# Expert matrices split once into high and low parts, the down product in three split terms, and a looser order of scatters

**Profile.** The page is one execution under the profiler, slowest core; times in us unless marked ns, Lnnn a source line. Parts: engine busy times, 40 slices in busy tenths (PEclk is TensorE's granted clock), DMA queues, the critical chain, the costliest instruction groups (busy, mean ns, idle before and its releaser), DMA issues.

```text
span 1192.9 us, 26092 instructions
## 1 busy us (share of the span) xinstructions
PE 1129.3 (95%) x7573; PEld 1035.2 (87%) x7574; DVE 971.6 (81%) x2392; ACT 809.0 (68%) x1200; POOL 577.2 (48%) x537
## 2 busy tenths in 40 slices
PE   5989999999999999999999995299999999999997
PEld 3788999999999999999999994188888888888885
DVE  6767888889888889888888875488888888888884
ACT  4888777777777777777777741266666666666663
POOL 3514354545454554545454311446565545566553
PEclk8889999999999999999999998599999999999999
DMA  8645565555656464646555414133534555525430
GB/s 258 63 47 62 69 71 76 66 74 69 75 67 81 63 81 67 77 71 71 73 70 74 58 23 124 54 76 52 151 49 101 148 141 133 132 47 153 98 50 4
DMA packets 64005, 99.00 MB, mean 83 GB/s; under 512 B 11703, under 2 KB 38328, under 8 KB 63906
## 3 DMA queue, kind: packets, MB, share of 16 engines
q0 software_dynamic: 35824, 52.58, 35.5%
q1 hardware_dynamic: 28082, 45.19, 13.1%
HBM read 216.36 MB, written 19.10 MB: 197 GB/s over the span
## 4 chain that ended last, share of the span: by engine, by line
PE 89%; DVE 3%; DMA 3%; issue 2%; POOL 2%; ACT 2%; POOLq 0%; DVEq 0%; ACTq 0%
PE bank L1501 18%; PE bank L1236 16%; PE bank L1515 11%; PE bank L1348 10%; PE bank L1347 10%; PE bank L1349 10%; PE bank L1373 8%; PE bank L1378 4%; PE bank L1399 1%; DMA out<-ysc,cidx 1%; POOL rstd L444 1%; PE bank L1273 1%; DVE bst L837 1%; PE bank L1261 1%; DMA lists<-expert_lists,list_row 1%
## 5 line engine op out<-in xcount | busy, mean ns | idle before, releaser
L1347 PE MATMUL bank<-V,pc 128*128 128x258 f32 x1024 | 310.5, 303 | 0.0
L1348 PE MATMUL bank<-V,pc 128*128 128x258 f32 x1024 | 291.3, 284 | 0.0
L1349 PE MATMUL bank<-V,pc 128*128 128x258 f32 x1024 | 288.8, 282 | 0.0
L539 ACT ACTIVATE pc<-bank 128x512 fp32r<-128x512 f32 x256 | 153.2, 598 | 137.3 <-PE bank L1236 132.3
L1501 PE MATMUL bank<-wup,xT 128*128 128x512 f32 x948 | 241.2, 403 | 0.9 <-DVE xT L1144 0.9
L900 DVE TENSOR_TENSOR pc<-bank,pc 128x512 fp32r<-128x512 f32 x256 | 176.3, 689 | 61.7 <-ACT pc L539 57.9
L513 POOL DMA_INDIRECT out<-ysc,cidx x79 | 136.2, 1724 | 163.0 <-DMA out<-ysc,cidx 73.9
L1501 PEld LDWEIGHTS bank<-wup,xT 128*128 128x128 f32 x948 | 174.7, 191 | 36.3 <-DVE xT L1144 1.3
L429 POOL MEMSET adjb<- 128x1024 bf16 x128 | 152.0, 1188 | 104.3 <-DVE dmx L884 104.2
L1349 PEld LDWEIGHTS bank<-V,pc 128*128 128x128 f32 x1024 | 195.6, 191 | 0.0
L1348 PEld LDWEIGHTS bank<-V,pc 128*128 128x128 f32 x1024 | 195.4, 191 | 0.0
(11 more groups left out here) (163 smaller groups left out, 1701.7 us busy)
## 6 DMA issues: line engine op xcount, KB each, us to landing
wexp<-in_L_ffn_w SPq DMA_DIRECT2D x243, 512.0 KB, 8.4
adjb<-in_adj POOLq DMA_DIRECT2D x128, 256.0 KB, 6.1
token_rows<-xrow SPq DMA_DIRECT2D x32, 130.0 KB, 5.3
E<-in_x SPq DMA_DIRECT2D x8, 512.0 KB, 9.0
xin<-in_x SPq DMA_DIRECT2D x32, 128.0 KB, 5.1
out<-xin SPq DMA_DIRECT2D x32, 128.0 KB, 4.3
xg<-token_rows,gidx POOLq DMA_INDIRECT x79, 3.6
out<-ysc,cidx POOLq DMA_INDIRECT x79, 3.8
```

Source lines behind the costliest of these rows:

```text
L539: act_copy = lambda o, i: nc.scalar.activation(o, i, ACT.Copy)
L1347: mm(acc[:, 0:VW], hi, V[:, j, 0, :], start=j == 0, stop=False)
L1348: mm(acc[:, 0:VW], hi, V[:, j, 1, :], start=False, stop=False)
L1349: ins = mm(acc[:, 0:VW], lo, V[:, j, 0, :], start=False, stop=j == T - 1)
```

**Timings so far.**

| what | value |
|---|---|
| median of 3 runs | 1200.04 us (1197.24 to 1202.13) |
| the profiled execution | 1194.68 us, span 1192.9 us |
| busy: PE, PEld, DVE, ACT, POOL | 95%, 87%, 81%, 68%, 48% |
| chain that ended last, by engine | PE 89%, DVE 3%, DMA 3%, issue 2%, POOL 2%, ACT 2% |
| one float32 down product, PE | 8 records of 380 ns mean (overlapping), 79 times |
| one split of a 128x1024 matrix | ACT 1051 ns (high part), DVE 1218 ns (low part), 158 times each |
| expert loads | 243 issues, 512 KB each, 8.4 us to landing (median) |
| scatters | 79, 1724 ns of POOL each, 3.8 us to landing (median) |

**Task.**

```python
x = x + gnn(layernorm(x), adj, W, a, w_ih, w_hh, b_ih, b_hh)   # masked softmax over 4096 neighbours, then a GRU cell
x = x + ffn(layernorm(x))

def ffn(x):                       # 16 experts, hidden size 512
    probs = softmax(x @ gate_w + gate_b)
    top_probs, top_idx = top_k(probs, 2)           # renormalised to a sum of 1
    h1 = x @ w1[e]; h2 = x @ w2[e]                 # 256 -> 512
    hidden = silu(h1) * h2
    return sum over the two experts of top_prob * (hidden @ w3[e])   # 512 -> 256
```

**Patch.** Every expert's w1 and w3 is split once, during the graph stage. That is 32 jobs, about one in each tile: a 512 KB load, a copy to fp32r by ACT (the high part), a subtraction by DVE (the low part), and a store of both parts (1 MB) to a tensor in device memory. In the slots these matrices are loaded split; w2 is still split in each slot. There are now four buffers, each with 2.5 MB for one expert in place of 1.5 MB. The down product becomes 12 fp32r matmuls of 256 columns, and DVE makes the low part of the transposed hidden values. PE takes w1 from the expert buffer, by an index in a register. A scatter waits for the one in front only at an expert's first slot, and otherwise for the one two in front. The slot table has two more rows, which the routing works out.

```diff
-    WB = 8
+    WB = 4
+    JOBS = 2 * NE
+            def jobs(i):
+                at_tile = lambda k: max(k - 2, 0) * JOBS // (T - 3)
+                return range(at_tile(i), at_tile(i + 1)) if i < T - 1 else range(0)
...
+            def stage(j):                                   # SP
+                u = j % 2
+                if j < 2:
+                    sp.wait_ge(s_wtr, 13)
+                else:
+                    sp.wait_ge(s_jst[u], (j // 2) * 16)
+                sp.dma_start(stg[:, u, 1, :].bitcast(F32), (w1v, w3v)[j % 2][j // 2]).then_inc(s_win[u], 16)
+            def keep(j):                                    # SP
+                sp.wait_ge(s_jlo, j + 1)
+                sp.dma_start(split_d[j // 2, j % 2], stg[:, j % 2, :, :].rearrange("p k f -> p (k f)").bitcast(F32)).then_inc(
+                    s_jst[j % 2], 16)
...
+            def staged_hi(j):                               # ACT, after chunks 6 and 7 of a tile
+                act_copy(stg[:, u, 0, :], stg[:, u, 1, :].bitcast(F32)).then_inc(s_jhi, 1)
...
+            def staged_lo(j):                               # DVE, at the end of a tile's body
+                V_.tensor_tensor(stg[:, u, 1, :], stg[:, u, 1, :].bitcast(F32), stg[:, u, 0, :].bitcast(F32),
+                                 ALU.subtract).then_inc(s_jlo, 1)
...
             def scatter(s):
+                if s >= 3:
+                    alone = table(pool, ALONE, s)
                 pool.wait_ge(s_fo, s + 1)
-                if s >= 1:
-                    pool.wait_ge(s_sc, s * 16)
+                if s >= 2:
+                    pool.wait_ge(s_sc[s % 2], (s // 2) * 16)
+                if 1 <= s <= 2:
+                    pool.wait_ge(s_sc[(s - 1) % 2], 16)
+                if s >= 3:
+                    pool.wait_ge(s_sc[(s - 1) % 2], pool.to_reg(alone))
...
+            def hidden_lo(s):                               # DVE, after the scaled output of the slot before
+                dve.wait_ge(s_fte, s + 1)
+                V_.tensor_tensor(hidT[:, 1, :], tp2[:, :], hidT[:, 0, :].bitcast(F32), ALU.subtract).then_inc(s_ftl, 1)
...
             def slot(s, r, m, st):                          # PE
                 if here:
+                    b0 = table(pe, BUF, s)
+                    wait_apart(pe, *waits)                  # this slot's expert weights have landed
...
-                            ins = mm(acc[:, 0:HID], xT[:, r % WR, a, k * P:(k + 1) * P],
-                                     wup[:, r % 2, n, b, k * HID:(k + 1) * HID], start=(k, a, b) == terms[0],
+                            w = wup[:, r % 2, b, lo:hi] if n == 1 else matrix(b0, W1 + b, lo, hi)
+                            ins = mm(acc[:, 0:HID], xT[:, r % WR, a, k * P:(k + 1) * P], w, start=(k, a, b) == terms[0],
...
-                    pe.wait_ge(s_fte, s)
+                    pe.wait_ge(s_ftl, s)
...
-                    for k in range(HB):
-                        ins = mm(accp[:, 0:F], hidT[:, k, :],
-                                 wexp[:, one(b1), 2, k * F:(k + 1) * F].rearrange("p o f -> p (o f)"), start=k == 0,
-                                 stop=k == HB - 1)
+                    terms = [(k, a, b) for k in range(HB) for a, b in ((0, 0), (0, 1), (1, 0))]
+                    for k, a, b in terms:
+                        ins = mm(accp[:, 0:F], hidT[:, a, k * P:(k + 1) * P], matrix(b1, W3 + b, k * F, (k + 1) * F),
+                                 start=(k, a, b) == terms[0], stop=(k, a, b) == terms[-1])
```

More of the change, by code:

```diff
@@ L55, in gnn_moe @@
     AHEAD = 6
-    WB = 8
+    WB = 4
+    MH = KB * HID
+    JOBS = 2 * NE
     KEPT = 2
@@ L98, in gnn_moe @@
         tok = sb("tok", [P, T], F32)
+        pair_i = sb("pair_i", [P, 2], I32)
+        pairs = sb("pairs", [P, 1], F32)
         gbias = sb("gbias", [P, NE], F32)
@@ L116, in gnn_moe @@
         wT = sb("wT", [P, 2, 2, KB, G3], F32R, gs)
+        early = ExitStack()
+        stg = sb("stg", [P, 2, 2, MH], F32R, early)
+        early.close()
         wnat = sb("wnat", [P, 2, 6, F], F32, gs)
@@ L166, in gnn_moe @@
         fs = ExitStack()
-        wup = sb("wup", [P, 2, 2, 2, KB * HID], F32R, fs)
-        wexp = sb("wexp", [P, WB, 3, KB * HID], F32, fs)
+        wup = sb("wup", [P, 2, 2, MH], F32R, fs)
+        wexp = sb("wexp", [P, WB, 4, MH], F32R, fs)
+        wraw = sb("wraw", [P, WB, MH], F32, fs)
         xg = sb("xg", [P, GR, RW], F32, fs)
@@ L172, in gnn_moe @@
         hid = sb("hid", [P, HID], F32, fs)
-        hidT = sb("hidT", [P, HB, P], F32, fs)
+        hidT = sb("hidT", [P, 2, HB * P], F32R, fs)
         ysc = sb("ysc", [P, WR, F], F32, fs)
@@ L180, in gnn_moe @@
         sci = sb("sci", [P, 2], I32, fs)
-        slot_val = sb("slot_val", [P, 3], F32, fs)
-        spread = sb("spread", [P, 3, SLOTS], F32, fs)
+        slot_val = sb("slot_val", [P, 5], F32, fs)
+        spread = sb("spread", [P, 5, SLOTS], F32, fs)
         esl = sb("esl", [P, SLOTS], F32, fs)
-        slot_tab = sb("slot_tab", [P, 3, SLOTS], I32, fs)
+        slot_tab = sb("slot_tab", [P, 5, SLOTS], I32, fs)
         list_row = sb("list_row", [P, 1], U32, fs)
@@ L270, in gnn_moe @@
         s_g = [sem(f"tokens_gathered{r}") for r in range(GR)]
-        s_sc = sem("outputs_added")
+        s_sc = [sem(f"outputs_added{u}") for u in range(2)]
         s_lw = sem("lane_weights_done")
@@ L280, in gnn_moe @@
         s_fm = sem("hidden_done")
+        s_win = [sem(f"weights_staged{u}") for u in range(2)]
+        s_jhi = sem("staged_hi_done")
+        s_jlo = sem("staged_lo_done")
+        s_jst = [sem(f"split_weights_stored{u}") for u in range(2)]
+        s_ftl = sem("hiddenT_lo_done")
         s_fth = sem("hidden_transposed")
@@ L287, in gnn_moe @@
         places = lists_d.rearrange("r (m o) -> (r m) o", o=1)
+        split_d = nc.dram_tensor("split_weights", (NE, 2, P, 2 * MH), F32, kind="Internal").ap()
         block = ctx.enter_context(nc.Block())
@@ L312, in at, with matrix, raw @@
             return slice(t, t + size) if isinstance(t, int) else bass.ds(t, size)
-        EXPERT, NEW, BUF = range(3)
+        EXPERT, NEW, BUF, FREE, ALONE = range(5)
         def table(eng, k, s):
-            return eng.value_load(slot_tab[0:1, k, at(s)], min_val=0, max_val=(NE - 1, 1, WB - 1)[k])
+            return eng.value_load(slot_tab[0:1, k, at(s)], min_val=0, max_val=(NE - 1, 1, WB - 1, SLOTS, 16 * SLOTS)[k])
         def one(b):
             return bass.ds(b, 1)
-        def matrix(b, n):
-            return wexp[:, b, n, :] if isinstance(b, int) else wexp[:, one(b), n, :].rearrange("p o f -> p (o f)")
+        def matrix(b, n, lo=0, hi=MH):
+            return wexp[:, b, n, lo:hi] if isinstance(b, int) else wexp[:, one(b), n, lo:hi].rearrange("p o f -> p (o f)")
+        def raw(b):
+            return wraw[:, b, :] if isinstance(b, int) else wraw[:, one(b), :].rearrange("p o f -> p (o f)")
+        W1, W3 = 0, 2
+        def jobs(i):
+            at_tile = lambda k: max(k - 2, 0) * JOBS // (T - 3)
+            return range(at_tile(i), at_tile(i + 1)) if i < T - 1 else range(0)
         def wait_apart(eng, *waits):
@@ L373, in _ @@
             sp.dma_start(lists_d[LISTS:LISTS + 1, :], nobody[0:1, 0:P]).then_inc(s_z, 16)
+            w1v, w2v = (w.rearrange("e (p k) h -> e p (k h)", k=KB) for w in (w1, w2))
+            w3v = w3.rearrange("e (p k) o -> e p (k o)", k=HB)
+            def stage(j):
[9 more added lines that the diff above has]
+                    s_jst[j % 2], 16)
             def body(i):
@@ L381, in body @@
                     sp.dma_start(x_of(i), x[i * P:(i + 1) * P, :]).then_inc(s_xr[i % 3], 16)
+                for j in jobs(i - 1):
+                    keep(j)
+                for j in jobs(i):
+                    stage(j)
                 if live(i, 2):
@@ L387, in body @@
                     sp.dma_start(rows[(i - 3) * P:(i - 2) * P, :], xrow[:, (i - 3) % 2, :]).then_inc(s_rows[(i - 3) % 2], 16)
-            w1v, w2v = (w.rearrange("e (p k) h -> e p (k h)", k=KB) for w in (w1, w2))
-            w3v = w3.rearrange("e (p k) o -> e p (k o)", k=HB)
             def first_weights():
                 sp.wait_ge(s_mm, T * CPT)
+                for u in range(2):
+                    sp.wait_ge(s_jst[u], (JOBS // 2) * 16)
                 for k in range(KEPT):
-                    for n, wv in enumerate((w1v, w2v, w3v)):
-                        sp.dma_start(wexp[:, k, n, :], wv[k]).then_inc(s_w0[k], 16)
+                    sp.dma_start(wexp[:, k, W1:W1 + 2, :].rearrange("p k f -> p (k f)").bitcast(F32), split_d[k, 0]).then_inc(s_w0[k], 16)
+                    sp.dma_start(wraw[:, k, :], w2v[k]).then_inc(s_w0[k], 16)
+                    sp.dma_start(wexp[:, k, W3:W3 + 2, :].rearrange("p k f -> p (k f)").bitcast(F32), split_d[k, 1]).then_inc(s_w0[k], 16)
             for i in range(LAST):
@@ L409, in load @@
                     return
[L410 to L413, removed]
+                e, new, b, free = (table(sp, k, s) for k in (EXPERT, NEW, BUF, FREE))
```

(99 more changed lines are left out.)

6 lines of the change are left out of this document (3 added, 3 removed).

**After the run.** Slower: a run takes 0.87% more time than it did.

The changed kernel takes 1209.7 us (median of 8 runs, 1207.65 to 1211.17) beside 1200.71 us for the kernel before on the same chip (8 runs, 1194.1 to 1204.68). The ratio is 1.0087, with a 95% interval of 1.0058 to 1.0116: slower by 9 us. It lies within the range that was given, 1183 to 1219, but on the other side of no change than the forecast of 1195.

What follows compares the result with a forecast made beforehand. PE was taken to bound both the graph stage and the experts' slots. 1200 us, less 6 for the down product and 2 for the tail, plus 3 for staging, gave 1195 us, with 1183 to 1219 in 8 cases of 10.

Steps and rivals of the forecast that it cites:

- the strongest way to the other side: Slots, PE's instruction stream: matrices by register behind a second table read might cost 0.3 us a slot, about 1218 us.
- The rival's other half: Slots: 18 matmuls of a slot take their matrix by a register, in place of 4; no separate price.
- The gain of the down product: Slots, PE: 1.55 us in place of 1.63, 0.08 us a slot, about 6 us less over 79 slots.
- the DMA engines' share of 0.41: DMA engines in the two stretches: at 0.57 and 0.41 they have room, so no cost was put in the sum.
- The staging in the graph stage: Graph stage: added DVE and ACT work fits on average; short PE delays cost 3 us for all.
- The tail: End of the kernel: the last scatter's looser wait gives back about 2 us.
- The low part of the hidden values on DVE: Slots: a DVE step of about 0.7 us should stay hidden behind about 3 us of PE work.

**Why the prediction was wrong.**

**The main cause.** The kernel is slower because PE's program now reads the slot table a second time in each slot, at the one place where PE has almost nothing in hand. With that read alone moved ahead of the wait for the hidden values, and every other part of the change kept, the kernel took 1183.37 us, 0.9853 of the kernel before (0.9815 to 0.9891), where the changed kernel has 1.0087 and 1209.7 us. With the wait for the slot's weights moved instead, which stands right behind that read, it stayed at 1210.07 us.

The trace of the changed kernel shows how. The reads of the table on PE's sequencer, in the view by tile (duration as smallest, median and largest in ns, then the first and the last start), all of them, and then one each of two neighbouring slots:

```profile
L333 PEldq TENSOR_LOAD <-slot_tab x158: 295/302/616, 771.9 to 1197.2; - x158
...
L333 PEldq TENSOR_LOAD <-slot_tab x1: 597/597/597, 871.4 to 871.4; - x1
...
L333 PEldq TENSOR_LOAD <-slot_tab x1: 305/305/305, 876.7 to 876.7; - x1
```

and DVE's hidden values of the same two slots:

```profile
870.57 0.69 DVE L1283 TENSOR_TENSOR hid<-bank,sil 128x512 f32<-128x512 f32 x1 [0.76 <-PE bank L1590]
...
875.88 0.69 DVE L1283 TENSOR_TENSOR hid<-bank,sil 128x512 f32<-128x512 f32 x1 [1.06 <-PE bank L1590]
```

The read starts 0.1 us after the hidden values are done (871.26 and 876.57): until then PE's instruction stream stands at the wait for them. From the end of the hidden values to the first weight load of the next up product 1.51 us pass with the long read (872.77) and 1.24 with the short one (877.81). Meanwhile PE works off what is left of the down product and four transposes of about 0.5 us in all. In the second slot the values came 0.66 us before PE reached the transposes (877.23), and the read was just covered; in the first they came 0.14 us before (871.40), and PE stood still for 0.8 us. In this case's rows, then, the read is not long but badly placed. The read is only a part of the stretch: some 0.75 us follow it in both slots. With the read ahead the same stretch is 0.56 us, so more than the read left it; what arithmetic on the value goes with it, no run separates.

```profile
870.87 0.69 DVE L1283 TENSOR_TENSOR hid<-bank,sil 128x512 f32<-128x512 f32 x1 [0.76 <-PE bank L1601]
...
872.12 1.25 PEld L1601 LDWEIGHTS bank<-wexp,xT 128*128 128x128 f32 x6
```

The Trainium skill's Perfetto Trace Analysis, section Sequencer Loop, says that a sequencer reads the next instruction, pushes it into a queue if it is an engine instruction, and starts to execute it itself if it is a control instruction. The rows agree: the first load that stands behind the read starts at 872.77, after the read's end at 872.0. The Trainium skill's DMA: Bandwidth & Descriptors, section Latency and other measured facts, gives about 600 ns as the floor of a `tensor_load`; here the median is 302 ns and only the longest reach 616, so the measurement decides.

The prediction named this as the strongest way to the other side, "18 matmuls of a slot take their matrix by a register ... behind a second table read", at 0.3 us a slot and 1218 us, but its sum put PE's instruction stream at nothing, with no row for that. That was the step that failed. The price was about right where it falls: in slots 16 to 71, which PE's program runs in a loop, a slot took 5.37 us with the read behind the wait and 4.98 with it ahead, 0.39 us in each of 56 slots, some 22 us. The rival's other half, the matrices by a register, costs little that shows: with the read ahead, the same 18 matmuls still take their matrices so.

**The gain of the down product was mis-sized.** It was put at 0.08 us a slot and 6 us in all, from weight loads: 1.55 us of the GRU's product of the same shape against 1.63 of the float32 one. But weight loads run ahead of their matmuls, and not always by as much: the first of the GRU product starts at 455.08 and its matmul at 455.31, 0.23 us apart, and the first of the float32 product at 908.62 and its matmul at 908.73, 0.11 apart. By the starts of the matmuls the same trace has 1.43 us (455.31 to 456.74) against 1.73 (908.73 to 910.46), 0.30 apart. PE's matmuls in the kernel before, then the new down product:

```profile
455.31 1.58 PE L1378 MATMUL bank<-wT,hT 128*128 128x256 f32 x12
456.74 0.38 PE L1236 MATMUL bank<-ident,xrow 128*128 128x128 f32 x2
...
908.73 1.89 PE L1515 MATMUL bank<-wexp,hidT 128*128 x8
910.46 0.63 PE L1236 MATMUL bank<-ident,hid 128*128 128x128 f32 x4
...
813.94 1.68 PE L1604 MATMUL bank<-wexp,hidT 128*128 x12
815.45 0.65 PE L1316 MATMUL bank<-ident,hid 128*128 128x128 f32 x4
```

The new product takes 1.51 us (813.94 to 815.45), 0.22 less than the float32 one. A slot in which PE waits for nothing falls from 5.21 to 4.94 us, 0.27 us a slot. With the read ahead, slots 16 to 71 took 278.94 us against 291.99 before: 13 us gained, more than was forecast for all slots. So the direction of this term was right and its size was over three times too small; with the read ahead the kernel was clearly faster.

**A wait that the prediction did not see.** It counted loads only by the DMA engines' share of 0.41. But with four buffers, every load from slot 4 on waits for a down product, the first five of them for the very first one, at 784.5 us. That put 10.76 us between slots 5 and 6. With the wait taken from the loads whose buffer was never used, these starts were 4.98 us apart and the kernel took 1201.7 us, 1.0045 of the kernel before: about 5 us less.

**More bytes at the wrong time.** The two experts loaded ahead of the routing are 5 MB in place of 3. Their transfers still ran when the token lists were written: the DMA engines' share from 750 to 755 us was 0.59 in the changed kernel and 0.00 before, and the last list write, which the whole routing waits for, took 9.14 us against 5.13. With only 2.5 MB loaded ahead, in the kernel without the wait above, it took 5.2 us; that kernel took 1203.4 us all the same, as PE then stood waiting for the second expert's load. The Trainium skill, DMA: Bandwidth & Descriptors, section Issuing engines are not separate DMA queues, says that transfers of all engines run on the same 16 DMA engines and interleave; these rows agree. What it costs differs between runs: the changed kernel with PE's program unrolled (1199.1 us) had its 5 MB nearly done by 750 us (a share of 0.11 from then to 755), and its last list write took 5.1 us. All eight profiles fit: where the 5 MB landed 1.8 to 3.7 us after that write was issued, it took 6.6 to 9.1 us (five kernels), and where the transfers ahead had landed before it, 5.1 to 5.2 us (three, the kernel before among them). The first up product's start varies besides for other reasons: with the wait for the weights moved, it was at 768.78 us although the list write took 7.9.

**What was right.** The staging in the graph stage was put at 3 us, with delays where a tile gets two jobs. Two tiles show such a delay, one of them here, in the chain that ended last:

```profile
289.49 2.79 PE bank L1453 x12
...
310.71 2.35 DVE stg L986 x2
...
330.76 2.79 PE bank L1453 x12
```

From one GRU product to the next but one, two tiles take 41.27 us in place of 40.80, so 0.5 us, and the two such places cost 0.9 us together. The mechanism was right and the size too large. The tail was right too: the last scatter starts 0.78 us after its data are ready, where it was 2.16 us before, so 1.4 us against the 2 that were forecast.

```profile
1201.57 0.48 DVE L1296 TENSOR_SCALAR ysc<-bank,lanew 128x256 f32<-128x256 f32 x1 [1.22 <-PE bank L1604]
1202.83 1.55 POOL L563 DMA_INDIRECT out<-ysc,cidx  x1 [2.16 <-DVE ysc L1296]
```

The low part of the hidden values on DVE stayed hidden, as was said: but for the late load at slot 6, no row of the slots shows PE waiting for it for long (5.7 us in the whole run, 4.1 of them at that load).

**The sum by the profiles.** Between the starts of slots 0 and 78 the kernel before takes 407.57 us, the changed one 419.67 and the one with the read ahead 395.57. So the read costs 24.1 us, the wait of the first loads some 5.7, and the rest of the change gains 17.7: together the 12.1 us that the slots lost. The later start adds 4.5 and the tail takes 1.2 off, which makes 15.4. That the time lies inside the stated range is luck in part: most of these 34 us of costs had no term in the sum, and a gain that it had put at 6 us and that came out three times as large hid half of them.

What stays open: which part of the 10 us by which runs of the kernel before differ among themselves lies in the list writes, why a table read takes 0.3 us in one slot and 0.6 in the next, and what fills the 0.75 us behind it.

**What to carry to other kernels.**

Behind the last wait of a round, an engine has only what that wait releases to hide its own program. Put table reads and what hangs on them ahead of it: here the place of one 0.3 us read decided between 1.5% faster and 0.9% slower. Read what a product takes from the starts of its matmuls as well as from its weight loads: here the loads hid most of a gain of 0.30 us. And when a pool of buffers is made smaller, or a preload larger, look at the first rounds by themselves: a wait that is free later can hold the first loads, and a preload can run into the small transfers that the next stage waits for.

**What the runs showed that was not expected.**

A table read of one number takes PE's sequencer 0.3 us at the median and up to 0.6. With that read behind the wait, looped slots alternated between 5.0 and 5.8 us in the first two thirds of the loop: in a slot that follows a held-up one the hidden values came earlier than PE needed them (0.66 us against 0.14 in the pair shown), so that the same read was covered. Unrolling PE's program took the looped slots from 5.37 to 5.21 us, so the loop, with its waits and addresses from registers, had a price as well, but the smaller one.
